# Two routed networks in one kernel: the first four tiles from a table of 14 images' counts, the other tiles by segments

**Profiler page.** The page is one execution under the profiler, slowest core; times in us unless marked ns, Lnnn a source line. Parts: engine busy times, 40 slices in busy tenths (PEclk is TensorE's granted clock), DMA queues, the critical chain, the costliest instruction groups (busy, mean ns, idle before and its releaser), DMA issues.

```text
span 2428.5 us, 40156 instructions
## 1 busy us (share of the span) xinstructions
PE 1748.2 (72%) x8918; PEld 942.4 (39%) x8919; DVE 1531.2 (63%) x5369; ACT 1021.8 (42%) x1718; POOL 1032.1 (42%) x1196
## 2 busy tenths in 40 slices
PE   0387777766777773699999999387777856899822
PEld 0333433333333332354444444244444433444412
DVE  2756555554555554476777777477666645788778
ACT  0433323323332322466666666144444423555411
POOL 0003333433333343366666666434455343666610
PEclk9788888887888885799999999699999977999955
DMA  9200010110001001422222221312121003222134
GB/s 271 90 18 28 28 36 27 35 33 31 27 27 36 23 28 37 101 74 68 73 68 72 74 68 51 87 44 71 54 59 55 17 23 94 77 70 74 34 123 154
DMA packets 180083, 149.20 MB, mean 61 GB/s; under 512 B 19302, under 2 KB 161822, under 8 KB 179960
## 3 DMA queue, kind: packets, MB, share of 16 engines
q1 hardware_dynamic: 153336, 98.05, 14.6%
q0 software_dynamic: 26624, 49.93, 6.1%
HBM read 76.00 MB, written 77.34 MB: 63 GB/s over the span
## 4 chain that ended last, share of the span: by engine, by line
PE 38%; DVE 20%; issue 14%; another core or an unknown queue 10%; POOL 7%; ACT 6%; SPq 2%; DMA 2%; DVEq 1%; ACTq 1%; POOLq 0%
PE banks L711 10%; PE banks L713 10%; PE banks L712 9%; PE banks L706 5%; POOL slot_rows L600 4%; ACT work L1011 2%; SPq L419 1%; DVE small L1817 1%; PE banks L724 1%; POOL tokens L649 1%; POOL tokens L646 1%; DVE small L1330 1%; DVE small L1215 1%; DVE work L1962 1%
## 5 line engine op out<-in xcount | busy, mean ns | idle before, releaser
L621 POOL DMA_INDIRECT ffn_rows<-work x448 | 466.3, 1041 | 317.9 <-issue 195.7
L600 POOL DMA_INDIRECT slot_rows<-work,small x384 | 386.7, 1007 | 456.2 <-DVE small L1898 179.9
L706 PE MATMUL banks<-small,work 128*128 128x128 f32 x1920 | 295.2, 303 | 322.3 <-ACT work L1011 122.5
L706 PEld LDWEIGHTS banks<-small,work 128*128 128x128 f32 x1920 | 248.8, 157 | 402.0 <-issue 239.8
L1708 DVE TENSOR_TENSOR work<-work 128x512 f16<-128x512 f32 x376 | 261.4, 695 | 12.9
L711 PE MATMUL banks<-work,wb_h 128*128 128x512 f16 x648 | 249.8, 386 | 23.8 <-DVE work L1724 8.6
L712 PE MATMUL banks<-work,wb_h 128*128 128x512 f16 x648 | 249.3, 385 | 0.0
L713 PE MATMUL banks<-work,wb_l 128*128 128x512 f16 x648 | 248.6, 384 | 0.0
L711 PE MATMUL banks<-work,wa_h 128*128 128x512 f16 x576 | 242.9, 422 | 3.6 <-ACT work L1042 3.3
L712 PE MATMUL banks<-work,wa_h 128*128 128x512 f16 x576 | 243.1, 422 | 0.0
L713 PE MATMUL banks<-work,wa_l 128*128 128x512 f16 x576 | 241.0, 418 | 0.0
(11 more groups left out here) (274 smaller groups left out, 2997.3 us busy)
## 6 DMA issues: line engine op xcount, KB each, us to landing
work<-slot_rows SPq DMA_DIRECT2D x112, 264.0 KB
work<-ffn_rows SPq DMA_DIRECT2D x48, 512.0 KB, 4.8
ffn_rows<-small SPq DMA_DIRECT2D x32, 256.0 KB, 3.7
work<-in_x SPq DMA_DIRECT2D x16, 512.0 KB, 3.3
out_image<-work SPq DMA_DIRECT2D x16, 512.0 KB, 2.6
ffn_rows<-work POOLq DMA_INDIRECT x448
slot_rows<-work,small POOLq DMA_INDIRECT x384
slot_rows<-small SPq DMA_DIRECT2D x17, 264.0 KB, 4.0
```

The lines of the kernel that those rows point to most:

```text
L600: pool_e.indirect_dma_start(slots, bass.IndirectOffsetOnAxis(ap=slot_i[:, row_buffer(p, i, k), tt:tt + 1], axis=0), rows[row_buffer(p, i, ...
L621: pool_e.indirect_dma_start(dst, bass.IndirectOffsetOnAxis(ap=idg[old.v][:, qq, 0:1].bitcast(I32), axis=0), yt[old.u][:, qq, :], None, bou ...
L706: last = pe.transpose(dst[:, tt * P:(tt + 1) * P], x, ident)
```

**Starting point.**

| what | value |
|---|---|
| median of 3 runs | 2428.53 us (2428.36 to 2436.68) |
| the profiled execution's own time | 2430.39 us |
| its span in the trace | 2428.5 us |
| mean granted TensorE clock | 0.872 of full speed |
| busy: TensorE, VectorE | 1748.2 us (72%), 1531.2 us (63%) |
| busy: GpSimd, ScalarE | 1032.1 us (42%), 1021.8 us (42%) |

**Reference program.**

```python
def _L0_ffn_ref(x, router_w, w1, w2, w3):          # 8 experts, 2 per token, hidden 341
    logits = flat @ router_w.T
    probs = softmax(logits)
    topk_probs, topk_idx = top_k(probs, 2)         # then normalised to gates
    h = silu(flat @ w1[e].T) * (flat @ w3[e].T)
    y = h @ w2[e].T
    out = sum over the two experts of gate * y

def _L1_ffn_ref(h, gate_w, gate_b, w1, b1, w2, b2): # 8 experts, 1 per token, hidden 512
    idx = argmax(softmax(x @ gate_w + gate_b))
    pos = running count of the tokens of the same expert
    kept = pos < C                                  # capacity C = 2560
    hmid = relu(buf[e] @ w1[e] + b1[e])
    y_tok = (hmid @ w2[e] + b2[e]) * (prob * kept)
```

**Modification.** A short table, made by VectorE in the last pass of A and of C from the counts of the first 14 images, gives the first four tiles (whole tiles of the lowest experts). SyncE loads these four before the tails are filled and before the last rows have been scattered; it fills the tails and waits for the scatters after them. GpSimd takes the ids of tiles 0 and 1 before it scatters the last image's rows. The table of the other tiles is laid out on 128 partitions, one tile in each: it walks over 16 segments (whole tiles of each expert not yet done, then the partial ones), and VectorE makes it behind the split of tile 0. TensorE turns its two columns into one row after tile 0's first matmuls, and VectorE copies them out. The tile rows `xt` move into the low parts of the convolution weights, which stage A used last, and the table's scratch into the high parts behind the second convolution's. Both networks share their semaphores for the table, the counts and the tails.

The diff, cut to its core:

```diff
@@ -321,7 +326,9 @@
         diag = [x[:, 0:2 * TAPS * P].rearrange("p (w k c) -> p w k c", w=2, k=TAPS) for x in (wb1_l, wb3_h)]
 
         tB = carve(work)
-        xt = [tB([QT, ROW]) for _ in range(4)]
+        yt = [tB([QT, C]) for _ in range(2)]
+        tB([shared_end - P * TPI])
+        idg = [tB([QT, 2]) for _ in range(4)]
         xh = [tB([TILE], F16) for _ in range(2)]
         xl = [tB([TILE], F16) for _ in range(2)]
         sg = [tB([TILE]) for _ in range(2)]
...
@@ -329,15 +336,18 @@
         gh = [tB([NJ1, TILE], F16) for _ in range(2)]
         gl = [tB([NJ1, TILE], F16) for _ in range(2)]
         ysb = tB([TILE])
-        yt = [tB([QT, C]) for _ in range(2)]
-        idg = [tB([QT, 2]) for _ in range(4)]
-
-        tT = carve(gl[0].rearrange("p j c -> p (j c)").bitcast(F32))
-        b_big = tT([TILES0, E])
+        tX = carve(wa_l[:, :].bitcast(F32))
+        xt = [tX([QT, ROW]) for _ in range(4)]
+
+        tT = carve(wa_h[:, 2 * (1 + TAPS) * P:].bitcast(F32))
         b_thr = tT([E, 33])
-        tT = carve(gl[1].rearrange("p j c -> p (j c)").bitcast(F32))
-        b_one = [tT([TILES0]) for _ in range(4)]
-        b_e = [tT([E]) for _ in range(4)]
+        b_full = tT([E, 32])
+        cnt, tiles, done = tT([E]), tT([E]), tT([E])
+        whole, base, step_to, passed, prod, before = tT([2 * E]), tT([2 * E + 1]), tT([2 * E]), tT([2 * E]), tT([2 * E]), tT([2 * E])
+        place_of = iota_t[:, 0:1]
+        tile_of = tT([2])
+        e_big, e_sum = tT([EARLY, E]), tT([EARLY, E])
+        e_one = [tT([EARLY]) for _ in range(3)]
 
         tF = carve(work)
         zf = [tF([PIX]) for _ in range(2)]
...
@@ -470,15 +480,10 @@
 
             def tile_loads(p, n, before, choices):
 
-                sp.wait_ge(sem(p + "table_ready"), 1)
-                for e in range(E):
-                    at_slot = sp.value_load(tail_i[0:1, e:e + 1], min_val=0, max_val=SLOTS - TILE)
-                    sp.dma_start(slots[bass.ds(at_slot, TILE), :].rearrange("(q p) c -> p q c", p=P),
-                                   fills).then_inc(sem(p + "tails"), 16)
-                sp.wait_ge(sem(p + "tails"), 16 * E)
+                late = p == "D_"
+                sp.wait_ge(sem("table_ready"), 3 if late else 1)
+                sp.wait_ge(sem("early_rows"), 2 if late else 1)
                 sp.wait_ge(sem("zeroed"), 16 * (TOKENS // TILE + 1))
-                for k in range(2):
-                    sp.wait_ge(sem(f"{before}scattered_rows{k}"), 16 * NT * choices // 2)
 
                 def load_tile(i):
                     if some(i.b * 2 - 6):
...
@@ -490,8 +495,16 @@
                     row = sp.value_load(tab_i[0:1, 0, bass.ds(i.b, 1)], min_val=0, max_val=SLOTS - TILE)
                     sp.dma_start(xt[i.v], slots[bass.ds(row, TILE), :].rearrange("(q p) c -> p q c", p=P)).then_inc(sem(f"{p}xt_loaded{i.v}"), 16)
 
-                for k in range(4):
+                for k in range(EARLY):
                     load_tile(Img(0, k, 4))
+                sp.wait_ge(sem("table_ready"), 4 if late else 2)
+                for e in range(E):
+                    at_slot = sp.value_load(tail_i[0:1, e:e + 1], min_val=0, max_val=SLOTS - TILE)
+                    sp.dma_start(slots[bass.ds(at_slot, TILE), :].rearrange("(q p) c -> p q c", p=P),
+                                   fills).then_inc(sem("tails"), 16)
+                sp.wait_ge(sem("tails"), 32 * E if late else 16 * E)
+                for k in range(2):
+                    sp.wait_ge(sem(f"{before}scattered_rows{k}"), 16 * NT * choices // 2)
                 with sp.Fori(1, n // 4) as q:
                     for k in range(4):
                         load_tile(Img(q, k, 4))
...
@@ -595,6 +608,11 @@
                     return
                 pool_e.wait_ge(sem(p + "slots_known"), i.b + 1)
                 apart(pool_e)
+                if isinstance(i.b, int) and i.b == IMAGES - 2:
+                    for k in range(2):
+                        pool_e.wait_ge(sem(f"{p}scattered_rows{k}"), 16 * TPI * (IMAGES - 2) * choices // 2)
+                        apart(pool_e)
+                    pool_e.sem_inc(sem("early_rows"), 1)
                 for k in range(choices):
                     for tt in range(TPI):
                         pool_e.indirect_dma_start(
...
@@ -634,9 +652,15 @@
                         pool_e.wait_ge(sem("A_tok_done"), nxt.b - 1)
                     pool_e.tensor_tensor(acc[nxt.u], act_o[of(0)], xcm[nxt.u], ALU.add).then_inc(sem("A_acc0"), 1)
 
-            sweep(pool_e, IMAGES, a_step)
-
-            sweep(pool_e, TILES0, lambda i: tile_step("B_", i, TILES0, back0, 2 * TOKENS), per=4)
+            def rows_then_tiles(step, p, n, dst, limit):
+
+                sweep(pool_e, IMAGES, step, behind=1)
+                for t in range(-1, 2):
+                    tile_step(p, Img(t // 4, t % 4, 4), n, dst, limit)
+                step(Img(IMAGES // 2, 1))
+                sweep(pool_e, n, lambda i: tile_step(p, i, n, dst, limit), per=4, first=2)
+
+            rows_then_tiles(a_step, "B_", TILES0, back0, 2 * TOKENS)
 
 
             def sum_rows(i):
...
@@ -733,6 +755,8 @@
                 for tt in range(TPI - 1):
                     later = mask[:, tt:tt + 1, :].to_broadcast([P, TPI - 1 - tt, E])
                     pe.matmul(pos[:, (tt + 1) * E:].rearrange("p (t e) -> p t e", e=E), ones, later, start=False, stop=False)
+                if isinstance(i.b, int) and i.b == IMAGES - 2:
+                    pe.matmul(sm_a[:, 32:32 + E], ones, msum16, start=True, stop=True)
                 before = msum16.unsqueeze(1).to_broadcast([P, TPI, E])
                 pe.matmul(pos.rearrange("p (t e) -> p t e", e=E), ones, before, start=False, stop=True).then_inc(sem(p + "pos_done"), 1)
 
...
@@ -843,7 +867,7 @@
             def counts(p):
 
                 pe.wait_ge(sem(p + "msum"), IMAGES)
-                pe.matmul(sm_a[:, 32:32 + E], ones, msum16, start=True, stop=True).then_inc(sem(p + "counts_done"), 1)
+                pe.matmul(sm_a[:, 32:32 + E], ones, msum16, start=True, stop=True).then_inc(sem("counts_done"), 1)
 
             def ffn(p, n, nj, gated, w1, w3, w2):
                 tbank = [psum[:, 0, :], psum[:, 1, :]]
...
@@ -894,8 +918,15 @@
                             ws = [x[:, bass.ds(f * (nj * C) + j * C, C)] for x in w2]
                             last = three(ybank, *ws, gh[old.u][:, j, :], gl[old.u][:, j, :], j == 0, j == nj - 1)
                         last.then_inc(sem(p + "y_done"), 1)
-
-                pe.wait_ge(sem(p + "table_ready"), 1)
+                    if isinstance(i.b, int) and i.b == 0:
+                        pe.wait_ge(sem("tiles_known"), 2 if late else 1)
+                        for k in range(2):
+                            last = pe.transpose(sm_a[0:1, (1 + k) * P:(2 + k) * P], tile_of[:, k:k + 1], ident)
+                        last.then_inc(sem("counts_done"), 1)
+                        pe.wait_ge(sem("table_ready"), 4 if late else 2)
+
+                late = p == "D_"
+                pe.wait_ge(sem("table_ready"), 3 if late else 1)
                 sweep(pe, n, step, per=4)
 
             counts("A_")
...
@@ -1287,6 +1318,36 @@
             dve.sem_inc(sem("setup_done"), 1)
 
 
+            def early_table(limit):
+
+                one = slice(0, 1)
+                dve.tensor_scalar(cnt, sm_a[:, 32:32 + E], float(limit), None, ALU.min).then_inc(sem("dve_steps"), 1)
+                dve.wait_ge(sem("dve_steps"), L.step())
+                dve.tensor_tensor(b_full, bcast(cnt, 32), iota_j[:, 1:33].unsqueeze(1).to_broadcast([P, E, 32]), ALU.is_ge).then_inc(sem("dve_steps"), 1)
+                dve.wait_ge(sem("dve_steps"), L.step())
+                dve.tensor_reduce(tiles, b_full, AX_X, ALU.add)
+                dve.memset(done, 1.0).then_inc(sem("dve_steps"), 1)
+                dve.wait_ge(sem("dve_steps"), L.step())
+                dve.tensor_tensor_scan(passed[:, 0:E], done, tiles, 0.0, ALU.mult, ALU.add).then_inc(sem("dve_steps"), 1)
+                dve.wait_ge(sem("dve_steps"), L.step())
+                dve.tensor_tensor(e_big, bcast(iota_i[:, 0:EARLY], E), passed[:, 0:E].unsqueeze(1).to_broadcast([P, EARLY, E]), ALU.is_ge)
+                dve.tensor_scalar(prod[:, 0:E], passed[:, 0:E], float(EARLY), None, ALU.min).then_inc(sem("dve_steps"), 1)
+                dve.wait_ge(sem("dve_steps"), L.step())
+                dve.tensor_reduce(e_one[0], e_big, AX_X, ALU.add)
+                dve.tensor_copy(done[:, 0:1], prod[:, 0:1])
+                dve.tensor_tensor(done[:, 1:E], prod[:, 1:E], prod[:, 0:E - 1], ALU.subtract)
+                dve.tensor_tensor(e_sum, e_big, tiles.unsqueeze(1).to_broadcast([P, EARLY, E]), ALU.mult).then_inc(sem("dve_steps"), 1)
+                dve.wait_ge(sem("dve_steps"), L.step())
+                dve.tensor_reduce(e_one[1], e_sum, AX_X, ALU.add)
+                dve.tensor_scalar(e_one[2], e_one[0], float(REG), None, ALU.mult).then_inc(sem("dve_steps"), 1)
```

(136 more changed lines are left out.)

**Forecast.** Both stage changes were taken as bound by a serial hand-over, not an engine; gains of 26 and 22 us, less what is given back, net 20 to 21 and 15 to 17, together 37, giving 2391.5 us, range 2380 to 2404.

**After the run.** Change in run time: -1.9%.

The changed kernel takes 2391.11 us (median of 9 runs, 2386.49 to 2397.06) against 2436.32 us for the kernel before (10 runs, 2428.36 to 2449.91): a ratio of 0.981, 95% interval 0.9786 to 0.9834. Two more executions on record, outside this comparison, took 2373.89 and 2395.09 us. The forecast was 2391.5 us.

The account below looks back on a forecast made before the run.

Parts of the forecast that it names:

- The size of the serial hand-overs: At both stage changes: TensorE turns tile 0 some 26 us earlier in the first network, 22 in the second.
- What held the first load: First network: VectorE's tile table, then last rows' scatters and tile load; second: table and eight fills taking 8.95 us to issue.
- The early table costs nothing: The first four tiles' table needs about 3 us, inside VectorE's idle 3.78 us (first network) and 10.20 us (second).
- What is given back: After the first turn: 4.5 us lost per network at tiles 0 and 1; tile 4 stalls 1 us, then 2 to 3.
- The term that was mis-sized: Fills and tile 4's load: old 16 us from first fill to landed tile, stalling TensorE 1 us and 2 to 3.

**Why the prediction was right.**

The main cause of the gain of 45 us (2436.32 to 2391.11) is that the first four tiles are loaded before the tails are filled and before the last image's rows have landed. Counted from the moment when the last slots are known, TensorE's first turn moved from 26.76 us behind it to 0.56 ahead in the first network, and from 23.08 behind to 0.49 ahead in the second; 17.6 and 16.3 us of this are still won at the turns that fetch tile 5, the sixth, when the pipe is full. That the wait for the rows must go is shown by a run: with the early tables kept, the fills behind the first loads, but the loads held until those rows had landed, the kernel took 2464.58 us against 2468.22 before, a ratio of 1.000 (0.9972 to 1.0028). That the fills must go too is read from the trace of the kernel before; no run tested it. In the second network the last fill landed at 2019.82 and the first load was issued at 2020.70, so letting the rows go alone would have gained nothing there. In the first network the rows landed at 988.07 and the fills were issued until 982.06; if the last fill took the 3.78 us to land that it took in the second network, an estimate, letting the rows go alone would have gained 2 to 3 us.

- **The size of the serial hand-overs.** The forecast had the first turn 26 us earlier in the first network and 22 in the second. It came 27.3 and 23.6 us earlier. Right.
- **What held the first load.** The forecast named, in the first network, the table and behind it the last rows' scatters; in the second, the table and the fills. For the first the scatters alone would have done: they run beside the table, from 966.13 us, and with the loads held for them alone the first turn stood at 26.47 us, as before. In the second, which scatters 8 times for the last image and not 16, it stood at 16.08, so 7 of the 23 us were table and fills, as forecast. Taking those alone off the path gained nothing in the end, since the full table beside tile 0 cost as much: the turns that fetch tile 5 came at 52.36 us, before at 51.88.
- **The early table costs nothing.** It took 3.02 us (3 were estimated, from eleven steps; ten follow one another) and ended 0.48 us before the tokens that VectorE waits for next. Right, with little to spare in the first network.
- **What is given back.** From the first turn to the turns that fetch tile 5, TensorE took 42.63 us where it had taken 32.92 in the first network, and 36.03 where it had taken 28.80 in the second: 9.7 and 7.2 us. The forecast said 4.5 us per network for the table beside tile 0, and 1 and 2 to 3 us for tile 4, so 5.5 and 6.5 to 7.5. TensorE stood 4.61 and 5.29 us before tile 1, and 0.96 us for tile 4's load in the first network. In the second, tile 4 did not stall it by over 0.5 us; there the sum came out right because of a term that the forecast did not have, the clock, and that is luck. After the 4.61 us of idleness TensorE was granted 0.50 of its full speed, the lower of its two levels (1.2 and 2.4 GHz), for tile 1's first matmuls, and 1.00 soon after: nine matmuls from 974.87 took 3.48 us, nine from 979.43 took 1.95, a loss of 1.5 us. In the second network it was granted 0.50 from 1988.10 to 1991.40, after the 5.29 us; six matmuls and a turn took 3.38 us there, and would have taken 1.7 at the pace of the later rows, by an estimate. The windows of the changed kernel's first network show the clock (stretch, its length, busy time of TensorE, weight load, VectorE, ScalarE, GpSimd, then granted clock, DMA share, GB/s):

```profile
968.20:970.00 1.80, 1.80 (x13) 1.03 (x11) 0.94 (x2) 1.66 (x3) 1.26 (x2) 1.00 0.12 38
975.00:977.80 2.80, 2.80 (x7) 0.91 (x6) 0.00 (x0) 0.15 (x1) 2.13 (x3) 0.50 0.70 197
978.50:982.00 3.50, 3.50 (x20) 1.84 (x18) 2.03 (x3) 1.21 (x2) 2.58 (x4) 1.00 0.42 117
```

- **The term that was mis-sized.** The first network was to keep 20 to 21 us; at the turns that fetch tile 5 it keeps 17.6. The forecast took the fills at their old cost, 16 us from the first fill to a landed tile; after the change TensorE turned tile 4 only 22.3 us after the first fill (974.80 to 997.06). The fills now run while the last image's rows are being scattered and the first tiles computed at once, and issuing them takes 14.56 us. Beside the scatters alone it took 9.66, in the kernel before; beside tiles alone, in the kernel with the held loads, 8.42. In the same stretch ScalarE stands 4.33 us for a releaser that the profile calls remote, and TensorE 3.37 us for it before tile 2; as TensorE then waited for tile 4's rows until 997.06 all the same, the time before tile 2 was not lost on top in this trace. The second network was to keep 15 to 17 and keeps 16.3; by the forecast's own terms (22 less 4.5 less 2 to 3) it would be 14.5 to 15.5, and the whole 35 to 36 us instead of 37.
- **TensorE's wait before tile 1 is not itself the loss.** With that wait put behind tile 1's matmuls the kernel took 2396.38 us, beside 2390.36 for the changed kernel on the same chip. In the second network the idle time came back as 4.23 us for tile 4's load: there the chain from the full table over the fills to tile 4's rows sets the pace. In the first it came back as 7.83 us before tile 2, behind ScalarE's late copy, and tile 4's rows were not waited for; what held ScalarE stays open.
- **The parts.** The first network's change alone gave a ratio of 0.9917 (0.9886 to 0.9947), the second's 0.9929 (0.9902 to 0.9956): 20 and 17 us of 2468, where a gain of the kernel at large would have left a ratio near 0.983 in both. The new places of the buffers alone gave 0.9994 (0.9966 to 1.0023), so they are not the gain.
- **The near hit.** That 2391.11 lies 0.4 us from the forecast of 2391.5 is luck. The forecast took 37 us off 2428.53, the median of three runs; ten runs gave 2436.32, and the gain was 45 us. The mechanism was right; its size was 8 us short.

Still open: the two hand-overs show 33.9 us in the traces, the parts alone add up to some 38, and the whole measured 45 us in one comparison and 41 in another (ratio 0.9827, 0.9788 to 0.9867). Single runs of the kernel before on one chip spread by 28 us (2454.47 to 2482.44), and the intervals meet; whether a few microseconds come from elsewhere was not settled.

**What to carry to other kernels.**

Where a stage must wait for all of its producer, look for the consumers that need only what is long there: four tiles known from the first 14 of 16 images hid hand-overs of 27 and 23 us. But taking one of two waits that run side by side off the path gains only the difference, as the run with early tables and held loads shows; look at what lands second. And what is moved beside the first tile is paid again if the next tile in line depends on it: here 9.7 of 27.3 and 7.2 of 23.6 us were given back, much of it while TensorE waited for the full table before tile 1 (4.61 and 5.29 us).

**What the runs showed of the hardware.**

From the first issue to the last, eight fills of 264 KB took 9.7 to 9.8 us beside GpSimd's scatters of 16 x 128 rows (the kernel before, that with the new buffers alone, that with the second network alone), and 8.4 us beside the first tiles' work (the held loads); where they met both, 14.6 to 16.0 us, in all four kernels that load early in the first network. In the same four, and there alone, ScalarE stood 2.4 to 6.4 us at a time in that stretch for a releaser that the profile does not know; with the held loads it did not. What that releaser is, no run here shows. The Trainium skill, "Runtime: NRT & Kernel Launch", section "Instruction fetch mechanics", says that each engine's sequencer fetches its next block of instructions by a DMA queue of its own; a late fetch under this load could look like that. The traces do not bear it out: the two instruction queues that they list carry no packet during any of these waits. In the changed kernel ScalarE goes on at 984.74 us, and those queues carry nothing between 962.3 and 990.0. A fetch by a queue that the trace does not list is not excluded.
